# Delta-rule memory stage: corner blocks turned by VectorE instead of TensorE, masks moved on Pool

**Profiler page.** The page is one execution under the profiler, slowest core; times in us unless marked ns, Lnnn a source line. Parts: engine busy times, 40 slices in busy tenths (PEclk is TensorE's granted clock), DMA queues, the critical chain, the costliest instruction groups (busy, mean ns, idle before and its releaser), DMA issues. The chain is left out here.

```text
span 4629.1 us, 135640 instructions
## 1 busy us (share of the span) xinstructions
PE 4065.8 (88%) x50498; PEld 3267.1 (71%) x50498; DVE 2870.9 (62%) x5184; ACT 2267.2 (49%) x4908; POOL 1898.1 (41%) x3632
## 2 busy tenths in 40 slices
PE   5899999999999999999999998679999998996666
PEld 4677777777777777777777776468888887885555
DVE  3566666666666666666666666365666665763555
ACT  2455655556556565665656555333333333332333
POOL 3365565655656556565555655321221211210000
PEclk7899999999999999999999999755555555555676
DMA  6556656465565655656556563232222232211221
GB/s 96 65 72 86 74 81 90 71 87 72 83 87 72 86 72 85 84 72 89 71 85 80 75 86 54 75 75 62 62 63 66 53 70 68 53 31 55 72 72 53
DMA packets 724089, 336.24 MB, mean 73 GB/s; under 512 B 570332, under 2 KB 663604, under 8 KB 723404
## 3 DMA queue, kind: packets, MB, share of 16 engines
q1 hardware_dynamic: 723788, 331.75, 45.8%
HBM read 197.34 MB, written 134.25 MB: 72 GB/s over the span
## 5 line engine op out<-in xcount | busy, mean ns | idle before, releaser
L1146 DVE TENSOR_TENSOR hs<-gl,P 128x544 f32<-128x544 f32 x512 | 368.3, 719 | 457.9 <-PE P L657 401.9
L1115 DVE TENSOR_REDUCE nmx<-P 91x3 f32<-91x816 f32 x512 | 512.8, 1002 | 186.0 <-PE P L532 164.4
L575 PE MATMUL P<-hs,w_s 128*128 128x272 f32 x2048 | 574.2, 404 | 0.0
L568 PE MATMUL P<-x,w_s 128*128 128x272 f32 x2048 | 565.9, 402 | 0.0
L913 ACT ACTIVATE gl<-P,vec_s 128x272 f32<-128x272 f32 x1024 | 435.8, 484 | 251.4 <-PE P L568 248.6
L1558 POOL TENSOR_TENSOR gram<-gram,mask_s 128x512 f32<-128x512 f32 x136 | 184.9, 1359 | 824.3 <-ACT gram L1483 824.2
L932 ACT ACTIVATE pT<-P 91x816 f32<-91x816 f32 x512 | 433.7, 847 | 57.9 <-PE P L547 47.1
L682 POOL TENSOR_TENSOR nparts<-nmx,ones_s 91x3 bf16<-91x3 f32 x512 | 106.3, 208 | 835.8 <-DVE nmx L1115 773.5
L568 PEld LDWEIGHTS P<-x,w_s 128*128 128x128 f32 x2048 | 360.9, 191 | 110.6 <-issue 38.7
L575 PEld LDWEIGHTS P<-hs,w_s 128*128 128x128 f32 x2048 | 351.1, 191 | 42.9
L1617 DVE TENSOR_TENSOR inv<-inv,tmp 128x62 f32<-128x62 f32 (+15 forms) x527 | 350.4, 665 | 22.9 <-issue 4.1
(11 more groups left out here) (206 smaller groups left out, 8665.3 us busy)
## 6 DMA issues: line engine op xcount, KB each, us to landing
kin<-feat_d SPq DMA_DIRECT2D x68, 768.0 KB, 8.7
feat_d<-feat SPq DMA_DIRECT2D x128, 318.5 KB
xb<-in_x SPq DMA_DIRECT2D x64, 429.0 KB, 9.7
qk_d<-parts SPq DMA_DIRECT2D x512, 51.0 KB
feat_d<-feat SPq DMA_DIRECT2D x64, 315.0 KB
qs<-qk_d SPq DMA_DIRECT2D x64, 204.0 KB, 4.5
ks<-qk_d SPq DMA_DIRECT2D x64, 204.0 KB, 4.7
rd<-read_d SPq DMA_DIRECT2D x192, 45.5 KB
```

Of the source, the lines that this page charges most:

```text
L568: last = mm(P[:, 2 * (e % 2) + k, 0:L], w1_s[:, e, k * D:(k + 1) * D], x2[:, p, :], start=True, stop=True)
L575: last = mm(P[:, 7, 0:L], w2_s[:, e, k, :], hs[:, e, k, :], start=False, stop=(e == E1 - 1 and k == 1))
L1115: V.tensor_reduce(nmx[:, h % 2, :], P[0:RT, 0:2, 0:3 * HALF].rearrange("p a (t c) -> p t a c", t=3), AX.XY, ALU.max, negate=True).then_inc ...
L1146: V.tensor_tensor(hs[:, e, :, :], gl[:, e % 2, :, :], P[:, 4 + e % 2, 0:L].unsqueeze(1).to_broadcast([128, 2, L]), ALU.mult)\
```

**Timings so far.**

| what | value |
|---|---|
| time, median of 3 runs | 4617.69 us (4615.75 to 4626.77) |
| the profiled execution | 4630.92 us, span 4629.1 us |
| busy in the span | TensorE (PE) 4065.8 us, VectorE (DVE) 2870.9, ScalarE (ACT) 2267.2, Pool 1898.1 |
| `memory` stage | about 3000 to 4213 us |
| granted TensorE clock in it, windows of 100 us | 0.52 to 0.59 |

**Task.**

```python
S, B, D = x.shape                      # here S = 64 steps, B = 272 streams, D = 128
q = dpfp((x @ Wq).reshape(S, B, HEADS, DK))
k = dpfp((x @ Wk).reshape(S, B, HEADS, DK))
v = (x @ Wv).reshape(S, B, HEADS, DK)
beta = jax.nn.sigmoid((x @ Wg).reshape(S, B, HEADS, 1))

def step(W, qkvb):
    qi, ki, vi, bi = qkvb
    v_exist = jnp.einsum('bhvk,bhk->bhv', W, ki)
    W = W + jnp.einsum('bhv,bhk->bhvk', bi * (vi - v_exist), ki)
    out = jnp.einsum('bhvk,bhk->bhv', W, qi)
    return (W, out)
_, outs = jax.lax.scan(step, W0, (q, k, v, beta))
out = outs.reshape(S, B, HEADS * DK) @ Wo + bo
```

**Change tried.** ScalarE writes the 32x32 diagonal blocks of a gram to a tile `corner` of their own (four copies of 32 partitions), and the rest of the gram (now without its first 32 columns) to `gram`. VectorE turns all corners of a period with one block transpose into `inv`, multiplies them by a negated lower-triangular mask, sets the diagonals to 1, solves in place, and turns the result into `invT` with a second block transpose. TensorE's `lower` and `inverse` and the evictions that belonged to them are gone. `first` waits for `invT_ready` and for its PSUM bank. Pool waits for the solve of the period and then masks eight pairs in a row.

```diff
-            def lower(n, b):                 # TensorE
-                ...
-            def inverse(n):
-                ...
             def first(n, r, b, c):
                 if c == 0:
                     pe.wait_ge(v_loaded[b], (r + 1) * 32)
-                    pe.wait_ge(invT_even, (n + 1) * 2)
-                    pe.wait_ge(invT_odd, (n + 1) * 2)
-                    if inside(n + 1):
-                        pe.wait_ge(low_even, (n + 2) * 2)
-                        pe.wait_ge(low_odd, (n + 2) * 2)
+                    pe.wait_ge(invT_ready, n + 1)
+                if known(n, 1):
+                    pe.wait_ge(o_ready, (n - 1) * QUADS + c + 1)
...
             def take_gram(n, b, p):          # ScalarE
                 act.wait_ge(gram_mm, n * PAIRS + p + 1)
-                A(gram[:, b, p, :, :, :], P[:, 0:4, 0:4 * B].rearrange("p g (h n) -> p g h n", h=2), ACT.Copy)\
-                    .then_inc(gram_out, 1)
+                blocks = P[:, 0:4, 0:4 * B].rearrange("p g (h n) -> p g h n", h=2)
+                if p == 0 and known(n, RING):
+                    act.wait_ge(lower_ready, n - RING + 1)
+                for q in range(4):
+                    f, col = slice(SUB * q, SUB * (q + 1)), SUB * (q % 2)
+                    last = A(corner[f, b, p, :, :, :], blocks[f, :, :, col:col + SUB], ACT.Copy)
+                last.then_inc(corner_out, 1)
+                A(gram[:, b, p, :, :, :], blocks[:, :, :, SUB:2 * B], ACT.Copy).then_inc(gram_out, 1)
...
-                    if inside(n + 1):        # Pool
+                if inside(n + 1):
+                    pool.wait_ge(solve_step, (n + 1) * SOLVE_STEPS)
+                    for s in range(PAIRS):
                         mask(n + 1, (f + 1) % RING, s)
...
+            def lower(n, b):                 # VectorE
+                dve.wait_ge(corner_out, (n + 1) * PAIRS)
+                if known(n, 1):
+                    dve.wait_ge(invT_ready, n)
+                V.transpose(inv[:, :, :, :].rearrange("p t c s -> p c t s"),
+                            corner[:, b, :, :, :, :].rearrange("p (c a) g h t -> p c t (a g h)", c=QUADS))\
+                 .then_inc(lower_ready, 1)
+
             def unit(n):
...
+                dve.wait_ge(lower_ready, n + 1)
+                V.tensor_tensor(inv[:, :, :, :], inv[:, :, :, :],
+                                below_s[:, :, :].unsqueeze(2).to_broadcast([128, SUB, 2, SUB]), ALU.mult)\
+                 .then_inc(inv_set, 1)
+                dve.wait_ge(inv_set, n * 3 + 1)
+                V.memset(flat[:, 0::2 * SUB + 1], 1.0).then_inc(inv_set, 1)
                 V.memset(flat[:, SUB::2 * SUB + 1], 1.0).then_inc(inv_set, 1)
...
             def solve(n):
-                for s in range(SUB - 1):
-                    shape = [128, SUB - 1 - s, 2, s + 1]
...
+                for s in range(1, SUB - 1):
+                    shape = [128, SUB - 1 - s, 2, s]
...
-            def take_inverse(n):
...
+            def turn_inverse(n):
+                dve.wait_ge(inv_set, (n + 1) * 3)
+                if known(n, 1):
+                    dve.wait_ge(u2_mm, n * QUADS)
+                V.transpose(invT[:, :, :].rearrange("p (c q) t -> p c t q", c=QUADS),
+                            inv[:, :, :, :].rearrange("p t c s -> p c t s")).then_inc(invT_ready, 1)
+
             def period(n, r, f):
+                unit(n)
                 solve(n)
-                take_inverse(n)
+                turn_inverse(n)
                 if inside(n + 1):
-                    unit(n + 1)
-                    take_low(n + 1)
+                    lower(n + 1, (f + 1) % RING)
```

More of the change, by code:

```diff
@@ L1178, in _, with memory @@
             schedule(Round())
-def memory(nc, feat_d, ident, read_mask, read_d):
+def memory(nc, feat_d, ident, read_mask, below, read_d):
     f32 = mybir.dt.float32
@@ L1186, in memory @@
     QUADS = PAIRS // 4
-    NT = SUB // 2
-    SOLVE_STEPS = 2 * (SUB - 1)
+    SOLVE_STEPS = 2 * (SUB - 2)
+    REST = 2 * B - SUB
     ctx = ExitStack()
@@ L1203, in memory @@
         kqt = sb("kqt", [128, 2, 6, 128])
-        gram = sb("gram", [128, RING, PAIRS, 4, 2, 2 * B])
-        low = sb("low", [128, SUB, 2, SUB])
+        gram = sb("gram", [128, RING, PAIRS, 4, 2, REST])
+        corner = sb("corner", [128, RING, PAIRS, 4, 2, SUB])
         inv = sb("inv", [128, SUB, 2, SUB])
+        below_s = sb("below_s", [128, SUB, SUB])
         tmp = sb("tmp", [128, SUB * SUB // 2])
@@ L1224, in memory @@
         gram_masked = sem("gram_masked")
[L1225 to L1228, removed]
+        corner_out = sem("corner_out")
+        lower_ready = sem("lower_ready")
         inv_set = sem("inv_set")
+        invT_ready = sem("invT_ready")
         solve_step = sem("solve_step")
-        inv_tr = sem("inv_tr")
-        invT_even = sem("invT_even")
-        invT_odd = sem("invT_odd")
         u1_mm = sem("u1_mm")
@@ L1293, in _ @@
             sp.dma_start(mask_s[:, :], read_mask).then_inc(consts2_in, 16)
+            sp.dma_start(below_s[:, :, :], below).then_inc(consts2_in, 16)
             periods(sp, period)
@@ L1313, in turn @@
                     pe.wait_ge(kqt_ready, n * PAIRS + p)
-                if p == 0 and known(n, 1):
-                    pe.wait_ge(low_even, n * 2)
-                    pe.wait_ge(low_odd, n * 2)
                 if p % 4 == 0:
@@ L1342, in carry @@
                    tile_position=(0, SUB))
-            def lower(n, b):
[L1346 to L1358, removed]
-            def inverse(n):
[L1362 to L1373, removed]
             def first(n, r, b, c):
@@ L1402, in across @@
                         last = mm(P[B * k + SUB:B * (k + 1), 6 + c, q * DH:(q + 1) * DH],
-                                  gram[f, b, pair, g, hd, SUB:B], u1[f, c, q // H, h * DH:(h + 1) * DH],
+                                  gram[f, b, pair, g, hd, 0:SUB], u1[f, c, q // H, h * DH:(h + 1) * DH],
                                   start=True, stop=True)
@@ L1429, in read @@
                         last = mm(P[B * u:B * (u + 1), 6 + c, x * 2 * DH:(x + 1) * 2 * DH],
-                                  gram[:, b, pair, g, hd, B:2 * B],
+                                  gram[:, b, pair, g, hd, SUB:REST],
                                   u2[:, c, q, :, :].rearrange("p k d -> p (k d)"),
@@ L1451, in period @@
                             turn(n + 1, s + 1)
-                inverse(n)
-                if inside(n + 1):
-                    lower(n + 1, (f + 1) % RING)
-            pe.wait_ge(consts2_in, 32)
+            pe.wait_ge(consts2_in, 48)
             pe.wait_ge(psum_set, 2)
@@ L1462, in _ @@
                     turn(0, s + 1)
-            lower(0, 0)
             periods(pe, period)
@@ L1545, in _ @@
                 take_gram(0, 0, s)
-            take_low(0)
             periods(act, period)
@@ L1557, in mask @@
                 pool.wait_ge(gram_out, n * PAIRS + p + 1)
-                tt(gram[:, b, p, :, :, B:2 * B], gram[:, b, p, :, :, B:2 * B],
+                tt(gram[:, b, p, :, :, SUB:REST], gram[:, b, p, :, :, SUB:REST],
                    mask_s[:, :].unsqueeze(1).unsqueeze(1).to_broadcast([128, 4, 2, B]), ALU.mult)\
@@ L1570, in period @@
                         rest(n - 1, (f - 1) % RING, s % 2)
-                    if inside(n + 1):
+                if inside(n + 1):
+                    pool.wait_ge(solve_step, (n + 1) * SOLVE_STEPS)
+                    for s in range(PAIRS):
                         mask(n + 1, (f + 1) % RING, s)
-            pool.wait_ge(consts2_in, 32)
+            pool.wait_ge(consts2_in, 48)
             for s in range(PAIRS):
@@ L1585, in _ @@
             chain = Chain(dve, solve_step, SOLVE_STEPS)
-            units = Chain(dve, inv_step, 2)
-            def unit(n):
[L1590 to L1596, removed]
-                V.memset(flat[:, SUB::2 * SUB + 1], 1.0).then_inc(inv_set, 1)
@@ L1599, in take_low @@
[L1599 to L1604, removed]
+            def lower(n, b):
[5 more added lines that the diff above has]
+                 .then_inc(lower_ready, 1)
@@ new lines, in unit @@
+            def unit(n):
+                flat = inv[:, :, :, :].rearrange("p t c s -> p (t c s)")
+                dve.wait_ge(lower_ready, n + 1)
[4 more added lines that the diff above has]
+                V.memset(flat[:, 0::2 * SUB + 1], 1.0).then_inc(inv_set, 1)
+                V.memset(flat[:, SUB::2 * SUB + 1], 1.0).then_inc(inv_set, 1)
@@ L1606, in solve @@
             def solve(n):
                 chain.start(n)
-                dve.wait_ge(inv_set, n + 1)
-                dve.wait_ge(low_even, (n + 1) * 2)
-                dve.wait_ge(low_odd, (n + 1) * 2)
-                for s in range(SUB - 1):
-                    shape = [128, SUB - 1 - s, 2, s + 1]
[L1613 to L1617, removed]
@@ L1618, in solve @@
-                chain.end()
[L1620 to L1624, removed]
+                for s in range(1, SUB - 1):
+                    shape = [128, SUB - 1 - s, 2, s]
```

(24 more changed lines are left out.)

**After the run.** New time over old: 0.9482, so faster.

The changed kernel takes 4377.56 us (median of 4 runs, 4373.79 to 4394.29), the kernel before in the same comparison 4619.33 us: 241.8 us less. Over all runs the ratio is 0.9482 (95% interval 0.9454 to 0.9509). The profiled execution has a span of 4374.7 us. The prediction said 4362 us.

What follows compares the result with a forecast made beforehand. The prediction took TensorE to set the pace in the middle of the stage; 235 us from fifteen full periods plus 20 us from the ends made 255 us, so 4362 us, range 4325 to 4425.

Steps and rivals of the forecast that it cites:

- Full periods: Memory stage: with both blocks and their waits off TensorE, a period falls from about 69 to 53 us; fifteen give 235 us.
- waits for instructions: TensorE, inside `lower`: 9.5 us over 13 periods, 0.7 us a period, counted in the fall to 53 us.
- VectorE's new chain: VectorE, each period: two transposes, a product and the shorter solve take 44 us and fit into the 53 us period.
- A block transpose of 128x2048 in f32: VectorE: each of the two transposes was put at 2.2 us, as a memset of 2048 took 1.76 us.
- a solve of 36: VectorE: the solve loses one step and its collisions with Pool's masks, and shrinks from 42.1 to about 36 us.
- ScalarE's evictions of a pair: ScalarE: four copies of 256 elements and one of 768 take about 2.3 us a pair, where the eviction was 1.03 us.
- The ends: First and last periods, set by VectorE's chain: about 30 us saved, 10 given back by longer evictions of sixteen pairs; net 20.
- The strongest way to the other side: VectorE's block transposes run about ten times slower, some 20 us each; chain 80 us, time about 4790 us; slower had 0.03.
- The granted clock: TensorE's stage work: the granted clock was expected to stay at 0.5, as before the change.

**Why the prediction was right.**

The change made the kernel 241.8 us faster (4619.33 to 4377.56 us) because it took two blocks of multiplications, and the waits for their evictions, off TensorE, which sets the length of every full period of the memory stage. The blocks turned an inverse (`inverse`) and the diagonal blocks of the next system (`lower`); VectorE now turns both in time in which it waited before. With as many multiplications put back on TensorE at the end of each period, read by nobody, the changed kernel took 4643.35 us: each period grew by 17.7 us, and the added multiplications lasted 17.2 us. (The two blocks had lasted 13.0; two thirds of the added multiplications had weights twice as large, and were slower.) With the two blocks left out of the kernel before, and nothing put in their place, it took 4385.03 us, though VectorE's solve kept its length and its collisions with Pool.

The prediction of 4362 us took 235 us from the full periods and 20 from the ends, 255 in all. In the pair of profiled executions the parts were 233.2 us and, for the ends, 21.2, together 254.4. The medians lie 241.8 us apart. The difference is mainly the profiled execution before, 4630.92 us, which was slower than every run of its comparison (4615.75 to 4626.77). That the sum agrees with the pair to 1 us is partly luck, as several of its terms missed and made up for each other:

- Full periods. The prediction took 15.0 us a period for the blocks and their waits and 0.7 us for gaps inside them that it called waits for instructions, and came to a period of 53 us. Measured were periods of 54.0. Two parts of the sum moved against each other. TensorE's busy time fell by 14.6 us a period, not by the 12.7 us of the blocks in the period that was read. Over all full periods the blocks had lasted 13.0 us, and 0.3 us more went with the single-column multiplications that belonged to them. The remaining 1.3 us are stage work that got shorter, as some of it now runs at the higher of the two clock levels: from 3175.70 to 3182.00 us the granted clock was 1.00, and 64 instructions of `read` took 2.06 us; from 3171.00 to 3175.00 it was 0.50, and they take 3.63. And the gaps didn't go with the blocks: labelled "issue", they were 60.6 us in these periods before and 75.1 us after, with 5800 TensorE instructions fewer. The step that missed is that one: the 0.7 us a period was expected to vanish, and 1.0 us was added. What causes these gaps wasn't tried. In the changed kernel they fell mostly where the DMA engines were busy (a mean DMA share of 0.79 in the gaps of 0.5 us or more, 0.33 over all full periods); in the kernel before less so (0.42 and 0.26).
- VectorE's new chain was put at 44 us and measured 44.1. That agreement is luck. The terms given (two transposes and a product at 2.2 us each, a solve of 36) add up to 42.6 us, not 44. A block transpose of 128x2048 in f32 was put at 2.2 us, from a memset of that size of 1.76 us; it takes 3.7 to 3.8 us. The solve takes 34.2. The Trainium skill, "Vector Engine (DVE) Microarchitecture Reference", section 3.8, says of the 32x32 transpose array that it sustains one element per cycle per lane. The transposes here were slower than the product beside them: 3.7 us for 2048 elements is 1.8 ns for each, while the tensor_tensor product of as many elements right behind it took 2.29 us, 1.1 ns for each. The first transpose reads elements 128 bytes apart and the second writes them so, while the product steps through neighbours; no run here tells the array from this access.
- ScalarE's evictions of a pair were put at 2.3 us and measured 2.35 (four copies in 1.54 us and one of 0.81). They stay hidden under the stage work. Where there is none, in the first sixteen pairs, a pair takes 4.45 us instead of 3.59, 14 us in all, where 10 had been allowed.
- The ends. Expected were 20 us net. The stretch up to the first use of an inverse gave 23.7 us. The last period gave nothing: VectorE's chain sets its length, there were no masks in it before either, and two transposes of 3.7 us and the product of 2.3 us take back what the missing blocks gave, 45.8 us against 44.7. The wait for the first load at the start of the stage was 2.5 us longer; it was 31.6 to 33.1 us in the three profiled kernels that load the new mask constant and 29.6 to 29.9 in the three without it. These parts make about 19 us. The 21.2 us above also hold what the change doesn't touch: the part behind the stage was 3.1 us shorter and the part ahead of it 1.4 us longer.
- The strongest way to the other side was a transpose ten times slower than assumed. It was 1.7 times slower, and the 9 us that VectorE waits in a period cover that.
- The granted clock was expected to stay at 0.5, the lower of the two levels (1.2 GHz). Over the full periods it was 0.55 before and 0.53 after.

Pool's part of the change, its masks moved behind the solve, is worth little. Alone, in the kernel before, it brought 8.3 us (ratio 0.9982, 0.9970 to 0.9993); in the trace the wait of TensorE for the solve in the first period fell by 7.8 us. Taken back from the changed kernel it cost about 15 us, with intervals that overlap. The wait in the first period grew by 7.5 us. In the full periods a solve of 39.9 us and a chain of 50.0 us still fit, and TensorE's idle time didn't grow; its busy time for the same instructions did, at a granted clock of 0.51 instead of 0.53, for a reason that isn't shown. The collisions themselves are real: with masks in between, single steps of the solve took 1.6 us that otherwise take 0.65. The Trainium skill, "SBUF — State Buffer", section "SBUF: two separate sides", says that a VectorE instruction with two inputs in SBUF and a GpSimd (Pool) instruction that reads SBUF hold their shared port one at a time, each for the whole instruction. The trace agrees: the steps that started under one of Pool's operations, of 1.3 to 1.6 us, were about 1 us longer, and a transpose, which has one input, kept its 3.70 us under a mask.

**What to carry to other kernels.**

Find the engine that has no wait between two periods, and price a change by what it takes from that engine; work moved to an engine that waits at the end of each period costs nothing until its chain reaches the period. Here 15.5 us a period were gained by giving VectorE 10 us of transposes and masking, which ran in its waiting time. To test such a claim, put work on the engine that nobody waits for and see whether the period grows by its duration. At the first and the last period other chains set the end, so price these by themselves.

**What the runs showed of the hardware.**

- A block transpose of 128x2048 f32 on VectorE, with inputs or outputs 128 bytes apart, takes 3.6 to 3.8 us, 1.6 times the product of the same size (2.29 us).
- On TensorE, at the same granted clock of 0.50 and with nothing to wait for, the f32 instructions of 32 columns came every 54.7 ns with 64x64 weights in two positions (191 in 10.45 us, the multiplications put back) and every 26 ns with 32x64 weights in four positions (`lower` in the kernel before, 271 in 7 us). The windows of `lower`:

```profile
4065.00:4067.00 2.00, 2.00 (x81) 2.00 (x78) 1.73 (x3) 0.00 (x0) 0.00 (x0) 0.50 0.03 8
4067.00:4070.00 3.00, 3.00 (x110) 2.91 (x104) 0.69 (x1) 0.60 (x1) 0.00 (x0) 0.50 0.02 5
4070.00:4072.00 2.00, 2.00 (x80) 2.00 (x76) 0.00 (x0) 0.00 (x0) 0.00 (x0) 0.50 0.00 0
```

- Four copies of 32 partitions x 256 elements on ScalarE took 1.54 us, about 0.38 us each, as one copy of 128x256 does (0.377 us in the kernel before): here a copy of a quarter of the partitions cost the same.
- TensorE's gaps labelled "issue" did not grow with the number of its instructions. Over the same fifteen periods they were 60.6 us in the kernel before (24025 instructions) and 66.4 with work put back (23997), but 75.1 in the changed kernel, 73.2 with its masks in between again and 93.6 with the two blocks left out (18234 or 18235 each).
